# Attention block on one core: the low halves of the numerators made by VectorE alone

**Trace summary.** One profiled execution on the slowest core, in us unless ns is written; L12 is line 12 of the kernel. 1 busy time (PEld: TensorE's weight loads), 2 busy tenths in 40 slices (PEclk: granted clock), 3 DMA queues, 4 the chain that ended last, 5 costly groups with the idle time before them and its releaser, 6 DMA issues.

```text
span 3342.9 us, 74125 instructions
## 1 busy us (share of the span) xinstructions
PE 3291.6 (98%) x30896; PEld 1753.6 (52%) x30896; DVE 2635.3 (79%) x2291; ACT 2478.6 (74%) x2766; POOL 1657.8 (50%) x1136
## 2 busy tenths in 40 slices
PE   7899999999999999999999999999999999999998
PEld 2455555555555555555555555555555555555554
DVE  6878778787787878878787787877878778787775
ACT  3877777777777777777777777777777777777776
POOL 0544636345373554635546364463634646455452
PEclk9999999999999999999999999999999999999999
DMA  3123232241332322323233222223223232242231
GB/s 123 39 55 86 68 89 64 52 111 46 86 76 44 108 62 73 86 50 91 62 75 82 74 71 61 80 74 89 58 58 96 61 86 67 49 111 53 57 83 42
DMA packets 250319, 242.09 MB, mean 72 GB/s; under 512 B 159360, under 2 KB 159360, under 8 KB 249984
## 3 DMA queue, kind: packets, MB, share of 16 engines
q1 hardware_dynamic: 249984, 237.36, 27.7%
HBM read 69.22 MB, written 33.55 MB: 31 GB/s over the span
## 4 chain that ended last, share of the span: by engine, by line
PE 96%; DVE 1%; ACT 1%; issue 1%; POOL 0%; DMA 0%; SPq 0%; ACTq 0%; DVEq 0%; POOLq 0%
PE sc L957 13%; PE sc L958 13%; PE proj L864 13%; PE proj L866 13%; PE proj L865 13%; PE o_acc L978 10%; PE side L936 8%; PE o_acc L984 7%; PE o_acc L972 3%; PE o_acc L974 2%; ACT p L527 1%; PE sc L864 1%; PE sc L866 1%; PE sc L865 1%; DVE max_all L671 0%
## 5 line engine op out<-in xcount | busy, mean ns | idle before, releaser
L527 ACT ACTIVATE p<-sc 128x1024 f32<-128x1024 f32 x1024 | 1048.5, 1024 | 764.2 <-PE sc L958 756.6
L390 POOL TENSOR_TENSOR pl<-p,ph 128x1024 f16<-128x1024 f32 x252 | 539.0, 2139 | 1483.9 <-ACT ph L534 1354.9
L671 DVE TENSOR_REDUCE max_all<-side 128x2 f32<-128x2048 f32 x512 | 1169.3, 2284 | 39.9 <-PE side L936 39.8
L534 ACT ACTIVATE ph<-p 128x1024 f16<-128x1024 f32 x1024 | 1082.5, 1057 | 24.5
L688 DVE TENSOR_TENSOR pl<-p,ph 128x1024 f16<-128x1024 f32 x772 | 1035.1, 1341 | 19.2 <-ACT ph L534 19.2
L957 PE MATMUL sc<-q_cross,k_cross 128*128 128x512 f16 x2048 | 777.1, 379 | 17.2 <-ACT p L527 15.5
L958 PE MATMUL sc<-q_main,k_main 65*128 65x512 f16 x2048 | 779.2, 380 | 0.0
L978 PE MATMUL o_acc<-v,ph 128*128 128x129 f16 x6144 | 574.9, 219 | 0.0
L645 DVE SCALAR_TENSOR_TENSOR nat_l<-proj,bq,nat_h 128x512 f16<-128x512 f32 x248 | 186.3, 751 | 357.7 <-ACT nat_h L506 356.5
L984 PE MATMUL o_acc<-v,pl 128*128 128x65 f16 x8192 | 414.6, 193 | 1.1 <-DVE pl L688 0.8
L972 PE MATMUL o_acc<-v,ph 128*128 128x65 f16 x2048 | 400.7, 196 | 0.5 <-ACT ph L534 0.5
(11 more groups left out here) (134 smaller groups left out, 3863.3 us busy)
## 6 DMA issues: line engine op xcount, KB each, us to landing
x_sb<-x SPq DMA_DIRECT2D x64, 512.0 KB, 5.7
stage<-x SPq DMA_DIRECT2D x120, 256.0 KB, 5.4
y<-stage SPq DMA_DIRECT2D x120, 256.0 KB, 2.0
q_cross<-nat_h SPq DMA_DIRECT2D x128, 128.0 KB, 2.3
q_cross<-nat_l SPq DMA_DIRECT2D x128, 128.0 KB, 2.3
k_cross<-nat_l SPq DMA_DIRECT2D x128, 128.0 KB, 2.4
k_cross<-nat_h SPq DMA_DIRECT2D x128, 128.0 KB, 2.3
q_main<-nat_h SPq DMA_DIRECT2D x128, 128.0 KB, 2.4
```

The source lines that it names most:

```text
L527: nc.scalar.activation(p32[:, s % 2, :, :], sc[:, :, :], ACT.Exp, scale=1.0 / MS).then_inc(exp_done, 1)
L534: nc.scalar.activation(ph[:, s % RING, :, :], p32[:, s % 2, :, :], ACT.Copy).then_inc(ph_done, 1)
L671: nc.vector.tensor_reduce(max_all[:, :, n], side[:, :, :, :].rearrange("p h k t -> p h (k t)"), axis=AX.X, op=ALU.max).then_inc(max_reduce ...
```

**Timings so far.**

| | before |
|---|---|
| time, median of 3 runs | 3344.9 us (3344.78 to 3346.91) |
| profiled execution, its own time | 3344.66 us |
| profiled execution, span | 3342.9 us |
| PE busy | 3291.6 us (98%) |
| DVE busy | 2635.3 us (79%) |
| ACT busy | 2478.6 us (74%) |
| POOL busy | 1657.8 us (50%) |
| granted TensorE clock, mean | 0.999 |

**Reference program.**

```python
def ref(x, gamma, beta, w_qkv, b_qkv, w_proj, b_proj):      # x: 16 x 512 x 32 x 32 f32
    xn = group_norm(x.reshape(16, 512, 1024), gamma, beta)  # 32 groups
    qkv = einsum('oc,bct->bot', w_qkv, xn) + b_qkv
    q, k, v = split(qkv, 3, axis=1)                         # 8 heads of 64, q and k scaled
    w = softmax(einsum('bct,bcs->bts', q, k))
    h = einsum('bts,bcs->bct', w, v)
    return xn + einsum('oc,bct->bot', w_proj, h) + b_proj
```

**Modification.** Before, GpSimd made the low half in steps 1, 5, 9 and 13 of every pair but the last, under a semaphore of its own. Now VectorE makes it in all sixteen steps, at the place where its own order of work already had the odd steps of the other rounds: behind the reading of `proj` and ahead of the reduction of the maxima. GpSimd's other work keeps its order.

```diff
-POOL_STEPS = (1, 5, 9, 13)
@@
-        def on_pool(g, s):
-            return s in POOL_STEPS and not (isinstance(g, int) and g == LAST)
-
         def wait_low(engine, g, s):
-            mine = sum(on_pool(g, t) for t in range(s + 1))
-            if on_pool(g, s):
-                engine.wait_ge(pool_pl_done, len(POOL_STEPS) * g + mine)
-            else:
-                engine.wait_ge(pl_done, (STEPS - len(POOL_STEPS)) * g + s + 1 - mine)
+            engine.wait_ge(pl_done, STEPS * g + s + 1)
@@ gpsimd
-            def low_numerators(g, s):
-                if not on_pool(g, s):
-                    return
-                pool.wait_ge(ph_done, g * STEPS + s + 1)
-                if s >= RING or not isinstance(g, int) or g > 0:
-                    pool.wait_ge(pv_done, g * STEPS + s - RING + 1)
-                nc.gpsimd.tensor_tensor(pl[:, s % RING, :, :], p32[:, s % 2, :, :], ph[:, s % RING, :, :],
-                                        ALU.subtract).then_inc(pool_pl_done, 1)
@@ gpsimd, phase (four places)
-                low_numerators(g, POOL_STEPS[0])
-                low_numerators(g, POOL_STEPS[1])
-                low_numerators(g, POOL_STEPS[2])
-                low_numerators(g, POOL_STEPS[3])
```

More of the change, by code:

```diff
@@ L190, in attention_block_kernel @@
         pl_done = sem("pl_done")
-        pool_pl_done = sem("pool_pl_done")
         pv_done = sem("pv_done")
```

**Outcome.** Change in run time: +1.0%.

The kernel takes 3380.09 us after the change (median of 4 runs, 3379.23 to 3381.82) against 3344.84 us; the ratio is 1.0101, with a 95% interval of 1.0090 to 1.0113. By the medians it is slower by 35.25 us. The profiled execution took 3381.82 us for a span of 3380.1 us, at a mean granted TensorE clock of 0.999, as before.

A forecast was written before the change was run, and what follows sets the result against it. TensorE was taken to bound the kernel. Gaps of 0.6 us (round 3), 0.4 (round 1) and 0.1 (round 5 and exponentials together), in 15 batches, made 15 x 1.1 = 16.5 us, so 3361 us, range 3344 to 3388.

The forecast's parts named there:

- TensorE bounds the kernel: Middle batch, phases 0 and 1: TensorE busy for all 51.2 us, so the change can only open gaps there, or none.
- Phase 0 loses about 1.1 us in each of 15 batches: Phase 0, rounds 1, 3 and 5: added subtractions meet the statistics; 15 x 1.1 = 16.5 us lost.
- 0.4 was forecast: Round 1 of phase 0: an estimated loss of 0.4 us per batch with statistics.
- 0.6 was forecast: Round 3 of phase 0: a delay of 1.14 us against 0.54 us slack at proj leaves a 0.6 us gap.
- Phases 1 to 3 have room: VectorE takes four added subtractions, 4.6 us per phase; phase 1 goes from 40.64 to about 45 of 51.2 us.
- VectorE gets something back: VectorE's subtractions average 1341 ns against 1.22 us alone; GpSimd's work was said to stretch them.
- The way to the other side: VectorE, freed of stretches, fits the four into phase 0 idle time too; no TensorE gap, 3345 us, chance 0.18.
- The upper end of the stated range: Whole kernel: 3388 us, the slow end of the predicted range; slower had chance 0.78.

**Why the prediction was right in direction and wrong in size.**

The change moves a subtraction of two SBUF tensors from GpSimd to VectorE in four of the sixteen steps of each phase. (A batch is four phases, a phase is eight rounds of two steps.) The forecast was 3361 us, 16.5 us more than before, and the kernel took 3380.09 us, 35 us more. The cause is that VectorE gets too much to do in two stretches of each batch: rounds 1 to 4 of phase 0, where it also takes the group-norm statistics, and rounds 4 to 7 of phase 1, where its subtractions must stand still while GpSimd makes `xl`, the low half of the normalised input. With `xl` and the statistics both cut down and every subtraction still on VectorE, the kernel took 3344.51 us, as before the change (ratio 0.9994, interval 0.9985 to 1.0004).

- *TensorE bounds the kernel, so the change can only open gaps on it.* Right. In batches 1 to 14 TensorE has no idle time before the change, and 1.24 us a batch after it, all of it waits for VectorE. With both cuts it has none again.
- *Phase 0 loses about 1.1 us in each of 15 batches, 16.5 us in all, because the statistics and the added subtraction delay the reading of the PSUM bank `proj`.* Right in mechanism, a little high. The trace gives 0.41 us behind round 1 (0.4 was forecast) and 0.38 us behind round 3 (0.6 was forecast), 12.5 us in all. With the statistics cut to 64 of 512 columns the ratio fell from 1.0101 to 1.0061, about 13 us, and phase 0 lost nothing. With GpSimd made to wait at its old places, so that its other work kept about its old times, the loss behind round 3 was 0.73 us and that of phase 0 1.14 us: the forecast's sum fits the old times of GpSimd's work, and it did not count that GpSimd's residual work, once freed, moves away from round 3.
- *Phases 1 to 3 have room, since phase 1 goes from 40.64 to about 45 us of 51.2, so they add nothing to the sum.* This is the step that failed, for phase 1. The sum was taken over the whole phase and with 1.14 us for each added subtraction. In rounds 4 to 7 VectorE was already busy for 22.23 us of 25.61, and became busy for 27.39 of 27.39, since a subtraction held by `xl` takes 2.5 to 2.8 us. The backlog delays the last reduction of the row maxima and what follows it, and there TensorE waits. Phase 1 and the head of phase 2 lose 21.8 us over the run, where nothing was forecast. With the four subtractions of phase 1 alone given back to GpSimd the kernel took 3360.95 us (ratio 1.0042), the 3361 us that had been forecast for the whole change; that the number is met so closely is in part luck, since its 0.6 us behind round 3 was too high, and the loss of the last batch (1.9 us) and most of that of batch 0 (4.8 us) were not in it. Phases 2 and 3 do have room in the middle batches: with both cuts their eight added subtractions per batch cost nothing there. Phase 2 of the last batch, which is shorter, loses 1.8 us in every version that has its added subtractions on VectorE and GpSimd free.
- *VectorE gets something back, because GpSimd's subtractions stretch it.* Wrong in sign, and wrong about which instructions stretch it. Before the change 143 of VectorE's 772 subtractions took over 1.6 us, and not one of them had begun inside a GpSimd subtraction that the change removes: 45 had begun inside an `xl` and 98 inside the work on the attention output (`att`). That work stays on GpSimd. Where its instruction starts first, VectorE's subtraction ends about 1.08 us after that one ends. Summed over the subtractions of a phase 1, what they take beyond 1.22 us each rose from 3.46 to 7.96 us per batch, and the mean of all subtractions from 1341 to 1378 ns. With `xl` cut to one column it was 1.62 us per batch, and the kernel took 3359.02 us (ratio 1.0038). Something was given back in small places, such as the subtraction of the group means in phase 0: 1.65 us before, and 0.14 us after, when no GpSimd instruction ran beside it.
- *The way to the other side, that VectorE fits all of it into its idle time.* It held for phases 2 and 3 only.

The upper end of the stated range, 3388 us, came from no term of the sum, so that the measured time lies inside the range says nothing for the mechanism.

That the added work and the collisions are both needed in phase 1 is shown: taking away either one alone, by giving the four subtractions back or by cutting `xl`, brings that phase's loss in a middle batch to 0.00 us. That new times of GpSimd's work do not make the total is shown too: with GpSimd still waiting at its old places and doing nothing there, the kernel took 3382.03 us. Not settled is how the phase's loss divides among the held subtractions. Most of it shows in round 7, but with the subtraction of step 13 alone given back to GpSimd the kernel still took 3375.37 us (ratio 1.0085), and TensorE's two waits ahead of round 7 stayed. That batch 0 loses 6.2 us against 2.0 of a middle batch is only argued: its phases 0 and 1 have no output tiles and are shorter (47.3 and 48.0 us before, against 51.4 and 51.1), so VectorE has less time for the same work.

**What to carry to other kernels.**

Before work is moved onto an engine with idle time, sum that engine's load over the rounds that fill a buffer's slack, not over a phase, and with the holds in it. Here the phase's average was 79% and that of its last four rounds 87%. Two more subtractions of 1.14 us would still have fitted there (22.23 + 2.28 = 24.5 of 25.61 us), and with `xl` out of the way they did; with the holds they did not. A subtraction with both inputs in SBUF cost VectorE its own 1.2 us when no GpSimd instruction was under way, and 2.5 to 2.8 us when it began inside a 2.13 us one, so price it with the GpSimd work that will stand beside it. And the work that GpSimd did here, 2.1 us on an engine at half load, was cheaper than 1.2 us on the engine that was close to full.

**What the runs showed of the hardware that was not expected.**

VectorE's two-input subtraction is not slowed in part by GpSimd but held: of the 186 that took over 1.6 us after the change, all began inside a GpSimd instruction, and 185 ended 1.07 to 1.09 us after the end of one. Not every overlap holds it. In 14 batches a subtraction began 0.64 us before the end of GpSimd's small power for the normalisation (`rstd`, 128x4, 1.02 us) and took 1.21 us, as if alone. The holding goes both ways, as this pair of the changed kernel shows: GpSimd's multiplication, begun inside a subtraction of VectorE that ended at 1534.45, took 1.87 us where the same shape takes 1.05 us alone.

```profile
1533.27 1.18 DVE L664 TENSOR_TENSOR pl<-p,ph 128x1024 f16<-128x1024 f32 x1
...
1533.48 1.87 POOL L426 TENSOR_TENSOR att_qh<-att,inv_sum 128x512 f16<-128x512 f32 x1 [4.80 <-issue]
```

The removal of a third of GpSimd's busy time (1657.8 to 1174.0 us) did not shorten the mean of VectorE's subtractions, since what holds them is GpSimd's other work: of the 186, 59 began inside an `xl`, 110 inside the work on the attention output, and 15 inside the normalisation. Each `xl` of the rows above starts when ScalarE has made its high half. Why more of them are held after the change was not tested by itself.
